# Two of eight expert heads: the second dot product moves from VectorE to GpSimd and ScalarE

### What does this kernel compute?

```python
A_in = in_a[indices]
B_in = in_b[indices]
A_out = out_a[indices]
B_out = out_b[indices]
gate = jax.nn.relu(scores)
hidden = x @ W_in.T
lin = jnp.einsum('bnd,bnhkd->bnhk', x, A_in) * gate
hidden = hidden + jnp.einsum('bnhk,bnhkd->bnd', lin, B_in)
hidden = jax.nn.gelu(hidden, approximate=False)
out = hidden @ W_out.T
lout = jnp.einsum('bnd,bnhkd->bnhk', hidden, A_out) * gate
out = out + jnp.einsum('bnhk,bnhkd->bnd', lout, B_out)
return out
```

### What does the change do?

With BY = 2, VectorE takes the second half's dot products of heads 0 to 5 alone. For heads 6 and 7 GpSimd multiplies the 512 elements of GB by `hg` in place, and ScalarE copies the product onto itself with a sum along the row into `lin`. In GpSimd's program the two multiplies of tile t stand behind the eight first-half gathers of tile t + 1 and ahead of its second-half gathers. In ScalarE's program the two sums stand behind the copy of `hgT` and ahead of the next tile's copy of `xt_`. VectorE multiplies `lin` by the gate when both sums are done.

```diff
--- before.py
+++ after.py
@@ -1262,6 +1262,8 @@
             keys = gflat[:, 4096:6144].rearrange("p (a b) -> p a b", a=16)
             gam, bet, cvb, bd, Dv = vec[:, 0:2], vec[:, 2:4], vec[:, 4:8], vec[:, 8:12], vec[:, 12:16]
             NT = 32
+
+            BY = 2
 
             W1K, W1M, W1P = load("w1k"), load("w1m"), load("w1p")
             GAT = [[load(f"g{half}{h}") for h in range(8)] for half in range(2)]
@@ -1615,7 +1617,7 @@
                             if t:
                                 dve_finish(dve, t - 1)
                             yield
-                    for h in range(8):
+                    for h in range(8 - BY):
                         dve.wait_ge(*PR.act.has("hg", t))
                         dve.wait_ge(*GAT[1][h].has(t))
                         dve.wait_ge(*PR.act.has("dg", t - 1, 7))
@@ -1624,7 +1626,9 @@
                             *PR.dve.tick("lin2", t, h))
                         if h % 2:
                             yield
-                    dve.wait_ge(*PR.dve.has("lin2", t, 7))
+                    yield from iter(range(BY // 2))
+                    dve.wait_ge(*PR.dve.has("lin2", t, 7 - BY))
+                    dve.wait_ge(*PR.act.has("dot", t, 7))
                     dve.tensor_tensor(lin[:, 8:16], lin[:, 8:16], gt_[:, :], ALU.mult).then_inc(*PR.dve.tick("lout", t))
                     yield
                 dve_finish(dve, NT - 1)
@@ -1723,6 +1727,12 @@
                         act.wait_ge(*PR.pe.has("oacc", t - 1, 1, h))
                         act.activation(dg[h], ident[:, :], ACT.Copy, scale=lin[:, 8 + h:9 + h]).then_inc(*PR.act.tick("dg", t, h))
 
+                def dots(t):
+                    for h in range(8 - BY, 8):
+                        act.wait_ge(*PR.pool.has("mul", t, h))
+                        act.activation(GB[:, h, 0:512], GB[:, h, 0:512], ACT.Copy, accum_out=lin[:, 8 + h:9 + h]).then_inc(
+                            *PR.act.tick("dot", t, h))
+
                 first_half(0)
                 for t in range(NT):
                     yield
@@ -1739,7 +1749,9 @@
                         yield
                     act.wait_ge(*PR.pe.has("hgT", t))
                     act.activation(hgT[:, :], psk.tile("hgT", t)[:, :], ACT.Copy).then_inc(*psk.emptied(PR.act, "hgT", t))
-                    for _ in range(4):
+                    for i in range(4):
+                        if i == 2:
+                            dots(t)
                         yield
                     if t + 1 < NT:
                         first_half(t + 1)
@@ -1763,6 +1775,12 @@
                                         bounds_check=4095, oob_is_err=False).then_inc(*GAT[half][h].tick(t))
 
             def pool(pool):
+                def multiply(t):
+                    pool.wait_ge(*PR.act.has("hg", t))
+                    for h in range(8 - BY, 8):
+                        pool.wait_ge(*GAT[1][h].has(t))
+                        pool.tensor_tensor(GB[:, h, 0:512], GB[:, h, 0:512], hg[:, :], ALU.mult).then_inc(*PR.pool.tick("mul", t, h))
+
                 pool.wait_ge(*LN.pe.total())
                 pool.wait_ge(*SW.pe.total())
                 for t in range(NT):
@@ -1771,9 +1789,12 @@
                         if t:
                             pool.wait_ge(*(PR.dve.has("hacc", t - 1, h) if h else PR.dve.has("hid", t - 1)))
                         gather(pool, 0, t, h)
+                    if t:
+                        multiply(t - 1)
                     for h in range(8):
                         pool.wait_ge(*PR.pe.has("oacc", t - 1, 1, h))
                         gather(pool, 1, t, h)
+                multiply(NT - 1)
                 layer_end(pool, *names)
 
             return {"pe": pe, "dve": dve, "act": act, "pool": pool, "sp": sp}
```

### What does the profiler show before the change?

One profiled execution on the slowest core, in us unless ns is written; L12 is line 12 of the kernel. 1 busy time (PEld: TensorE's weight loads), 2 busy tenths in 40 slices (PEclk: granted clock), 3 DMA queues, 4 the chain that ended last, 5 costly groups with the idle time before them and its releaser, 6 DMA issues.

```text
span 3951.4 us, 47259 instructions
## 1 busy us (share of the span) xinstructions
PE 3601.8 (91%) x16340; PEld 2035.4 (52%) x16340; DVE 2520.7 (64%) x6414; ACT 1679.1 (42%) x3112; POOL 1142.6 (29%) x1174
## 2 busy tenths in 40 slices
PE   8899999888888999899859999999899999999998
PEld 6477877545445544555435555556543333433332
DVE  4534433564899888898754444443467887677783
ACT  3344334223433344333423333332247666566666
POOL 0611111421456555555512222222221111011111
PEclk7999999989999999999979999999899999999999
DMA  4356555213666666666620000000111111111100
GB/s 160 140 176 205 205 178 183 87 37 105 190 192 213 200 198 195 207 199 195 199 65 3 0 0 1 0 0 1 38 25 27 24 25 33 30 30 28 33 17 22
DMA packets 121759, 382.07 MB, mean 97 GB/s; under 512 B 28240, under 2 KB 56032, under 8 KB 111536
## 3 DMA queue, kind: packets, MB, share of 16 engines
q0 software_dynamic: 57328, 301.90, 24.2%
q1 hardware_dynamic: 63104, 75.05, 6.6%
q10 hardware_dynamic: 1088, 2.10, 0.2%
HBM read 322.32 MB, written 31.20 MB: 89 GB/s over the span
## 4 chain that ended last, share of the span: by engine, by line
PE 61%; DVE 24%; ACT 6%; issue 4%; POOL 3%; DMA 1%; POOLq 0%; ACTq 0%; SPq 0%; DVEq 0%
PE ps L184 47%; PE ps L2476 5%; DVE pm L2624 4%; PE ps L1963 2%; DVE gathB L1622 2%; DVE mi L1564 2%; PE ps L1445 2%; DVE hacc L1606 2%; DVE ps L2627 2%; POOL xs_sorted L1160 1%; ACT P L2757 1%; DVE mx L1560 1%; DVE fa L1872 1%; PE ps L2016 1%; DVE tm L1522 1%
## 5 line engine op out<-in xcount | busy, mean ns | idle before, releaser
L2757 ACT ACTIVATE P<-ps 128x512 f32<-128x512 f32 (+3 forms) x1280 | 587.0, 546 | 214.9 <-PE ps L184 212.7
L2624 DVE TENSOR_REDUCE pm<-ps 128x1 f32<-128x512 f32 x768 | 484.6, 684 | 113.9 <-PE ps L184 113.4
L1761 POOL DMA_INDIRECT gathB<-in_tab,idx x256 | 283.3, 1106 | 372.8 <-PE ps L1445 302.6
L184 PE MATMUL ps<-QS,KS 49*128 49x512 f32 (+3 forms) x1280 | 335.7, 425 | 16.7 <-DVE pm L2624 12.9
L1761 POOL DMA_INDIRECT gathA<-in_tab,idx x256 | 274.3, 1071 | 225.0 <-DVE gte L1578 147.3
L184 PE MATMUL ps<-KS,QS 48*128 48x512 f32 (+3 forms) x1280 | 308.2, 429 | 15.7 <-DVE pm L2627 6.3
L2476 PE MATMUL ps<-P,Va 128*32 128x512 f32 (+3 forms) x2560 | 309.9, 557 | 5.2 <-POOL P L2814 2.7
L2814 POOL TENSOR_SCALAR_AFFINE_SELECT P<-P 128x256 f32<-128x256 f32 x256 | 103.2, 406 | 712.9 <-ACT P L2757 712.4
L184 PEld LDWEIGHTS ps<-QS,KS 49*128 49x128 f32 x1280 | 159.1, 191 | 227.5 <-DVE pm L2624 82.2
L184 PE MATMUL ps<-f,K 128*128 128x512 f32 x1024 | 253.3, 399 | 13.9 <-POOL f L2221 11.3
L2627 DVE CUSTOM_DVE_ANT_0 ps<-ps,past 128x128 f32<-128x128 f32 (+3 forms) x512 | 239.9, 515 | 28.2 <-PE ps L184 26.3
(11 more groups left out here) (359 smaller groups left out, 6973.4 us busy)
## 6 DMA issues: line engine op xcount, KB each, us to landing
xs_sorted<-zero SPq DMA_DIRECT2D x1, 9088.0 KB, 33.8
xs<-xs_sorted SPq DMA_DIRECT2D x71, 128.0 KB, 2.2
ys_sorted<-ys SPq DMA_DIRECT2D x71, 128.0 KB, 1.7
KS<-hi SPq DMA_DIRECT2D x256, 32.0 KB, 2.0
QS<-hi SPq DMA_DIRECT2D x256, 32.0 KB, 2.0
gathA<-in_tab,idx POOLq DMA_INDIRECT x256, 5.7
gathB<-in_tab,idx POOLq DMA_INDIRECT x256, 5.1
KS<-lo SPq DMA_DIRECT2D x128, 32.0 KB, 2.0
```

Of the source, the lines that this page charges most:

```text
L184: m = pe.matmul(out, w, x, start=start and i == 0, stop=stop and i == len(pairs) - 1, skip_group_check=True)
L1761: pool.indirect_dma_start(out=(GA, GB)[half][:, h, :], out_offset=None, in_=d[f"tab{half}"], in_offset=bass.IndirectOffsetOnAxis(ap=idx[t ...
L2624: v = dve.tensor_reduce(m, p, AX.X, ALU.max)
L2757: act.activation(P_[:, hh, off:BW], psx.tile("s2", j, n, kt, pr, hh)[:, off:BW], ACT.Exp).then_inc(*psx.emptied(MN.act, "s2", j, n, kt, pr ...
```

### What were the times without the change?

| What | us |
|---|---|
| median of three executions | 3946.99 |
| lowest and highest | 3936.1, 3949.83 |
| the profiled execution, its own time | 3954.14 |
| its span in the profile | 3951.4 |

### Faster or slower?

The edit cost 3.0% of the run time.

The changed kernel takes 4067.27 us (4053.88 to 4075.81), the kernel before 3949.84 us in the same comparison. The ratio is 1.0296 with a 95% interval of 1.0276 to 1.0316: slower by 117 us. The profiled execution has a span of 4065.4 us.

What follows compares the result with a forecast made beforehand. A loop through GpSimd was taken to bound the kernel: 21.9 + 2.8 + 0.6 + 0.3 + 6.3 = 31.9 us a tile, already the present period; ScalarE backlog of 32 x 3 = 96 us led to 4040 us, range 3975 to 4110.

Steps and rivals of the forecast that it cites:

- the relief of VectorE: VectorE loses two products of 0.69 us a tile, 1.4 us, at most 44 us over 32 tiles.
- The step on the loop: GpSimd's gathers, multiplies, then sum, gate and way to the next gather take 31.9 us a tile, already the present period.
- what follows: After the multiplies: ScalarE's last sum 0.6 us, VectorE's gate 0.3 us, first diagonal to first second-half gather 6.3 us.
- backlog on ScalarE: Put-off ScalarE work between sums and diagonals: 2 to 4 us a tile, less where TensorE's longer tiles hide it; 96 us.
- The step on ScalarE: Sums issued soon after hgT wait for GpSimd's products, blocking ScalarE some ten microseconds of most tiles and piling up work.
- The way to the other side: Multiplies fit GpSimd's 9.8 us idle time, ScalarE's work loosely placed, VectorE's whole relief shows: 3903 us; chance 0.07 faster by over 0.5%.

### Why the prediction held: most of the loss is the loop, and a second cause was not foreseen

The prediction was 4040 us in a range of 3975 to 4110 us; measured were 4067 us, slower by 2.96%.

**The main cause: the multiplies lengthen a loop through GpSimd.** Each GB buffer exists once, so a tile runs in a circle: GpSimd's sixteen gathers, its two multiplies, ScalarE's sums, VectorE's gate product, ScalarE's diagonals, TensorE's reads of GB, and again the gathers. Before the change GpSimd's 9.8 us of idle time a tile ran beside VectorE's dot products. The multiplies were put behind the last first-half gather, so that, in three tiles of four, everything up to the next gathers now starts from their end. A tile took 31.7 us and takes 35.7 us: 21.3 us of gathers, 2.5 us of multiplies and 11.9 us of standing still until TensorE frees the buffer. With the same multiplies put four gathers earlier the kernel was only 35 us slower than the kernel before (3979 against 3944 us, timed together) instead of 117 us, so their place at the end of the loop is worth about 82 of the 117 us. The earlier place did not win this by sparing VectorE, which was busy for 2533.5 us there and for 2522.6 us in the changed kernel. TensorE's clock is not the cause either: its granted share fell from 0.944 to 0.931 on average, but the same 16340 matmuls kept TensorE busy for 3608.1 us against 3601.8 us, only 6 us more.

**The second cause, which the prediction did not have: VectorE stands still while GpSimd multiplies.** It priced the relief of VectorE as pure gain, at most 44 us, and gave the multiplies no price on VectorE. In the trace with the multiplies four gathers earlier, a VectorE dot product of 512 that meets them takes 2.89 us instead of 0.69 us. In the changed kernel even instructions on 128x8 elements took 3.21 us instead of 0.17 us, a sum of two tensors (L1578) and the minimum of one tensor and a constant (L1576) alike:

```profile
1474.02 3.21 DVE L1578 TENSOR_TENSOR gte<-mx 128x8 f32<-128x8 f32 x1
1474.70 2.49 POOL L1782 TENSOR_TENSOR gathB<-gathB,hg 128x512 f32<-128x512 f32 x2
...
1760.60 3.21 DVE L1576 TENSOR_SCALAR idx<-gf 128x8 uint32<-128x8 f32 x1
1761.27 2.50 POOL L1782 TENSOR_TENSOR gathB<-gathB,hg 128x512 f32<-128x512 f32 x2
```

With the two heads' products left out altogether VectorE was busy for 2479.1 us; in the changed kernel, with the same instructions left to it, for 2522.6 us. So the change takes 41.6 us of work from VectorE and lengthens the rest by 43.5 us. The Trainium skill, page "SBUF — State Buffer", section "Who interferes with whom", says that a VectorE instruction with two SBUF inputs contends with a GpSimd instruction that reads SBUF, and that the ports they share are an exclusive lock. The trace agrees: VectorE's dot products and convolution steps were lengthened (the latter from 750 to 925 ns on average), while its reductions of PSUM were not. With the multiplies four gathers earlier, such a reduction ran beside them in its usual 0.69 us. The lines are the convolution steps before and after the change, then that reduction and the multiplies beside it:

```profile
L1522 DVE SCALAR_TENSOR_TENSOR tm<-xsb,mcw,tm 128x512 f32<-128x512 f32 x96 | 71.3, 750 | 2.3
L1524 DVE SCALAR_TENSOR_TENSOR tm<-xsb,mcw,tm 128x512 f32<-128x512 f32 x96 | 88.1, 925 | 8.7 <-ACT tm L1665 6.4
...
1567.02 2.50 POOL L1782 TENSOR_TENSOR gathB<-gathB,hg 128x512 f32<-128x512 f32 x2
1568.65 0.69 DVE L1562 TENSOR_REDUCE mx<-ps 128x4 f32<-128x512 f32 x1 [2.53 <-PE ps L184]
```

The trace shows the lengthening; its price in time is only bounded. With the multiplies put four gathers earlier the kernel is 49 us slower than with multiplies and sums left out, beside 54.4 us of lengthening. But with four multiplies of 128x256 on a scratch tile added to the kernel before, whose products nobody waits for, VectorE's instructions were lengthened by 42.5 us and the kernel was only 21 us slower.

**The step on the loop: right in kind, a little small, with terms off both ways.** It counted 21.9 us of gathers, 2.8 us of multiplies and 7.2 us of what follows, and 2 to 4 us of backlog on ScalarE, less what TensorE's long tiles hide. The multiplies took 2.5 us, and what follows with its backlog took 11.9 us where the middle of the estimate was 10.2 us. On average over 31 tiles the 11.9 us are 2.2 us from the end of the multiplies to the gate product (forecast 0.9), 1.9 us from there to the first diagonal, where ScalarE's backlog falls (1.4 us before the change, forecast 2 to 4 us more), and 7.9 us from the first diagonal to the next gather (forecast 6.3 us, from a single tile; 6.4 us on average before the change). So the backlog on ScalarE was put too high and TensorE's part of the loop too low. Only one tile in four has a backlog like the forecast one, 4.2 us with a table load of 1.28 us among it. The forecast of 3 us a tile made 96 us; the trace shows 4.0 us a tile.

**The step on ScalarE: the blocking is real, and worth less than the loop.** The prediction had ScalarE blocked for some ten microseconds of most tiles. It waited 203.9 us for the products in all, 6.4 us a tile, and 9.5 us at the longest. With the sums put later in its order, behind the copy of xt_, and nothing else moved, the kernel took 4036 us and the loss was 92 us instead of 117 us. With the sums kept in their place but the multiplies left out it took 3932 us, as much as with both left out: the sums themselves (0.63 us and 0.19 us to read the total) cost nothing that can be measured. They block ScalarE only because the products come late.

**The way to the other side: its price was far too high.** The prediction said that, if the multiplies fitted into GpSimd's idle time, VectorE's whole relief would show, with 3903 us. With the two heads' products left out and nothing paid for them the kernel took 3933 us against 3946 us before: 14 us, a third of the 41.6 us that VectorE was relieved of. TensorE was busy for 885.33 of the 950 us from 1000 to 1950 us there. What takes up the rest was not isolated. So even without contention and without the longer loop there was little to gain.

**What stays open.** From the kernel without the two heads' products to the changed kernel there are 131 us: 49 us for the multiplies at the earlier place and 82 us for moving them to the end of the loop. That the 49 us are all VectorE's standing still is argued and not shown, and an overlap of the two causes was not taken apart. With both moves, multiplies earlier and sums later, the kernel took 3996 us, 17 us more than with the first alone, and VectorE waited 49.7 us for the sums instead of 4.2 us; so the pieces do not simply add.

### What carries over to other kernels?

An engine's idle time is room for more work only if what hangs on that work has slack too: follow the buffer around its whole circle, and put the added work as early as its inputs allow, not at the end, where the rest of the circle waits for it (four gathers earlier won back 82 of 117 us here). Before moving such elementwise work from VectorE to GpSimd, subtract the time that VectorE will stand still for it; here that was 43.5 us against 41.6 us of work moved. And price the relief by leaving the work out once: here it was worth 14 us, and every placing of the multiplies that was tried lost time.

### What did the runs show of the hardware?

- In the changed kernel VectorE stood still for both of two multiplies that GpSimd issues one behind the other. An instruction that started some 0.7 us ahead of the recorded start of the multiplies was held until they ended, up to 3.0 us longer beside 2.5 us of multiplies (3.21 us instead of 0.17 us, 3716 ns instead of 689 ns). Between four smaller multiplies with a semaphore wait between them VectorE got in (1.10, 0.74 and 0.82 us instead of 0.69, 0.41 and 0.41 us).
- Instructions of 128x8 elements lost as much as those of 128x512 (3.0 us each), one with a single tensor as input among them. A reduction of 128x512 from PSUM beside the same multiplies lost nothing (0.69 us).
- GpSimd multiplied 128x512 f32 in 1.27 us here and in 1.38 us in another layer, where the output was fp32r; VectorE's dot product of the same size, with its sum, took 0.69 us.
